# Gate bank freed by its silu, up bank by the product; half A's z transposes ahead of the router

## Chip, cores and metric

The kernel runs on all eight NeuronCores of one Trainium2 chip. Each core computes one batch row (512 tokens of 128 channels) and no core talks to another. The metric is the device time of the slowest core, in microseconds (us). All figures below are of core 4 of the profiled execution, the slowest one, where nothing else is said.

## What is computed

A linear attention layer, a mixture of experts (MoE), a spiking block (LIF neurons: R, K, V products, then a spiking feed-forward part) and the same MoE again, each with a residual. The change touches only the MoE and the seam from the first MoE to the spiking block:

```python
scores = xt @ Wg
ew, ei = jax.lax.top_k(scores, K)          # K = 2 of E = 8 experts
ew = jax.nn.softmax(ew, axis=-1)
combine = combine.at[jnp.arange(T)[:, None], ei].add(ew)
for e in range(E):
    h = jax.nn.silu(xt @ W1[e]) * (xt @ W3[e])      # hidden size 256
    out = out + combine[:, e:e + 1] * (h @ W2[e])
```

What follows the first MoE is `x + srwkv_forward(layernorm(x), ...)`: `z`, the normalised MoE output, is transposed and multiplied by Wr, Wk and Wv, and three chains of spiking steps run over the products.

## The kernel before

The 512 tokens of a core are two halves, A and B, of 256. Each MoE is run per half, which gives four units in the order A1, B1 (first MoE), A2, B2 (second). Every engine has its own instruction list, written out by hand, and works through it in order; semaphores tie the lists together.

**One unit.** `mixture` runs over the eight experts e. TensorE (PE) does for each expert two chunks c of 128 hidden channels: `up(u, e, c)` (line 403) fills two PSUM banks, `up_banks[c][0]` with the gate product (W1) and `up_banks[c][1]` with the up product (W3). Each bank takes three matmuls (`three`, line 320: lo by hi, hi by hi, hi by lo), each recorded as a weight load and a matmul, and the loads follow each other by some 0.12 us, so that a bank takes 0.35 us of PE and a chunk 0.70. The banks of chunk 0 are named up_a in the profile, those of chunk 1 up_b. ScalarE (ACT) applies silu to the gate bank (`silu_of`, line 725, signal `silu_done`), and VectorE (DVE) multiplies it with the up bank into `hidden` (`gate_product`, line 1196, signal `gated`). An expert later PE multiplies `hidden` with W2 (`down`, line 430). The result is weighted by `comb`, the combine weights, on DVE in A1 and B2 and on ACT in B1 and A2 (the units of `ASIDE`, where PE adds the weighted parts up in a bank, `add`, line 458).

**Bank reuse.** There are two banks for each chunk number. `up` waits at line 413 until the product of the same chunk number of the expert before is done, and only then starts to write either bank. ACT's `silu_of` waits for the same signal, as the `silu` tile is reused too.

**Routing.** After chunk 1 of expert 1, PE runs `router` (line 469): six matmuls of 8 columns. ACT copies the scores (line 740), DVE finds the two best (lines 1170 to 1183), ACT computes their weights by tanh (lines 744, 747), DVE makes `comb` (line 1193). In the units of `ASIDE` the scores lie in the bank of the down products, so that `down(u, 0)` also waits for the copy of the scores.

**The seam in B1.** At the end of A1, DVE finishes A's MoE output and its statistics, GpSimd (POOL) the reciprocal deviation, and DVE writes A's z (`z_norm`, tile `z_tok`, which the profile calls xn) after the product of expert 0, chunk 1 of B1. On PE, behind B1's router, `z_features(A)` (line 527) transposes z in two pieces into the bank `side0`, and `rkv_products(A)` (line 534) waits until ACT has copied it to `zT` (line 800; the profile calls it xnT) and does three products (lines 542 to 544). ACT copies them into `x_pair` in three steps behind the tanh weights (`rkv_fill`, line 802). DVE then starts A's chain of spiking steps (line 1273 first), 51 dependent steps of some 0.29 us that it does between the products of B1, with the thresholds of A's chain (line 1301), the last weighing of B1 and the statistics of B's z behind them.

**Order on the queues around the change.** PE in B1: up(0,0), up(0,1), up(1,0), up(1,1), router, z_features(A), rkv_products(A), down(0), up(2,0). ACT in B1: silu of (0,0), (0,1), (1,0), (1,1), scores copy, copy to zT, tanh, two weight copies, three fills, weighing of expert 0, silu of (2,0). SP only loads inputs and stores the output; POOL has one reciprocal deviation per half in this stretch. Between the MoEs, `keep_warm` runs matmuls that compute nothing (line 334).

Of the kernel before, what the change touches and what calls it, by code (L numbers as in the profile page):

```python
# [26 lines left out]
def build_program(nc, dram):  # L27
# [16 lines left out]
    CHUNKS = HID // P  # L44
# [22 lines left out]
    with ctx:  # L67
# [3 lines left out]
        def sem(name):  # L71
            return ctx.enter_context(nc.semaphore(name))
# [149 lines left out]
        s = namedtuple("Signals", signals)(*[sem(n) for n in signals])  # L222
# [11 lines left out]
        A, B = 0, 1  # L234
        UNITS = [Unit(m * HALVES + h, m, h) for m in range(MOES) for h in range(HALVES)]
        A1, B1, A2, B2 = UNITS
# [5 lines left out]
        def scores_bank(u):  # L242

            return down_bank if u in ASIDE else side1
# [28 lines left out]
        def tiles_of(h):  # L273
            return range(h * HT, (h + 1) * HT)

        def span(h):
            return slice(h * HN, (h + 1) * HN)
# [39 lines left out]
        def _(pe):  # L317
            mm, transpose = nc.tensor.matmul, nc.tensor.transpose

            def three(out, w_hi, w_lo, m_hi, m_lo):  # L320

                mm(out, w_lo, m_hi, start=True, stop=False)  # L322
                mm(out, w_hi, m_hi, start=False, stop=False)  # L323
                return mm(out, w_hi, m_lo, start=False, stop=True)  # L324
# [78 lines left out]
            def up(u, e, c):  # L403
                if u is A1 and c == 0:
                    pe.wait_ge(s.experts_hi_done, e // PER_GROUP + 1)
                    if e // PER_GROUP < DVE_GROUPS:
                        pe.wait_ge(s.dve_lo_done, e // PER_GROUP + 1)
                    else:
                        pe.wait_ge(s.pool_lo_done, e // PER_GROUP + 1 - DVE_GROUPS)
                n = (u.no * E + e) * CHUNKS + c  # L410
                if n >= CHUNKS:

                    pe.wait_ge(s.gated, n - CHUNKS + 1)
                hi, lo = x_hi[:, span(u.half)], x_lo[:, span(u.half)]
                banks = [up_banks[c][k][:, 0:HN] for k in range(2)]
                w_at = [slice(k * HID + c * P, k * HID + (c + 1) * P) for k in range(2)]
                if e == 0 and c == 0:

                    pe.wait_ge(of_half[u.half].hi_done, u.moe + 1)
                    for k in range(2):  # L420
                        mm(banks[k], experts_lo[:, e, w_at[k]], hi, start=True, stop=False)
                        mm(banks[k], experts_hi[:, e, w_at[k]], hi, start=False, stop=False)
                    pe.wait_ge(of_half[u.half].lo_done, u.moe + 1)
                    for k in range(2):
                        mm(banks[k], experts_hi[:, e, w_at[k]], lo, start=False, stop=True).then_inc(s.up_ready, 1)
                else:
                    for k in range(2):
                        three(banks[k], experts_hi[:, e, w_at[k]], experts_lo[:, e, w_at[k]], hi, lo).then_inc(s.up_ready, 1)

            def down(u, e):  # L430
# [27 lines left out]
            def add(u, e):  # L458

                where = sum_bank(u)[:, 0:HN]  # L460
                if e == 0:
                    if u is A2:
                        pe.wait_ge(of_half[A].d_filled, 1)
                    mm(where, ident, flat(part(res[u.moe], u.half)), start=True, stop=False)
                pe.wait_ge(s.scaled, scaled_before(u, e) + 1)
                mm(where, ident, flat(weighted[:, e % 2]), start=False, stop=(e == weighed_aside(u) - 1))\  # L466
                    .then_inc(s.weighed, 1)

            def router(u):
                pe.wait_ge(s.gate_split, 2)  # L470
                if u is B2:
                    pe.wait_ge(s.sum_copied, 2)
                if u in ASIDE:

                    pe.wait_ge(s.weighed, u.no * E)
                for n, j in enumerate(tiles_of(u.half)):
                    t = slice(j * P, (j + 1) * P)
                    at = SCORES.start + n * E
                    last = three(scores_bank(u)[:, at:at + E], x_hi[:, t], x_lo[:, t], gate_hi[:], gate_lo[:])
                last.then_inc(of_half[u.half].router_ps, 1)  # L480
# [9 lines left out]
            def mixture(u, before, beside):  # L490

                for e in range(E):
                    for c in range(CHUNKS):
                        up(u, e, c)
                        beside.get((e, c), nothing)()
                    if e == 1:
                        router(u)
                        beside.get((e, CHUNKS), nothing)()
                    if e:
                        down(u, e - 1)  # L500
                        if e > 1 and u in ASIDE:
                            add(u, e - 2)
                    beside.get(e, nothing)()
# [23 lines left out]
            def z_features(h):  # L527
                to = of_half[h]
                pe.wait_ge(to.z_done, 1)
                if h == A:  # L530
                    pe.wait_ge(of_half[B].lo_done, 1)
                transposes(side0, z_tok, tiles_of(h)).then_inc(to.zT_ps, 1)

            def rkv_products(h):
                to = of_half[h]
                pe.wait_ge(to.zT_done, 1)
                if h == A:
                    pe.wait_ge(s.lif_w_loaded, LIF_LOADS)
                else:
                    pe.wait_ge(of_half[A].rkv_filled, RKV)  # L540

                mm(side0[:, 0:HN], rkvo_w[:, 2], zT[:, span(h)], start=True, stop=True).then_inc(to.rkv_ps, 1)
                mm(side1[:, 0:HN], rkvo_w[:, 0], zT[:, span(h)], start=True, stop=True)
                mm(side1[:, HN:2 * HN], rkvo_w[:, 1], zT[:, span(h)], start=True, stop=True).then_inc(to.rkv_ps, 1)
# [80 lines left out]
            mixture(A1, None, {1: lambda: features(B1)})  # L625
            pe.wait_ge(of_half[B].lo_done, 1)
            last_down(A1)
            mixture(B1, A1, {(1, 2): lambda: (z_features(A), rkv_products(A))})
            add(B1, E - 2)
            down(B1, E - 1)  # L630
            pe.wait_ge(of_half[A].rkv_filled, RKV)
# [38 lines left out]
        def _(act):  # L670
# [63 lines left out]
                act.wait_ge(h.xT_ps, u.moe + 1)  # L734
                activation(x_hi[:, span(u.half)], side0[:, 0:HN], ACT.Copy).then_inc(h.hi_done, 1)

            def top_weights(u, between):
                h = of_half[u.half]
                act.wait_ge(h.router_ps, u.moe + 1)
                activation(flat(part(scores, u.half)), scores_bank(u)[:, SCORES], ACT.Copy).then_inc(h.scores_done, 1)  # L740
                between()

                act.wait_ge(h.lead_done, u.moe + 1)
                activation(part(lead_tanh, u.half), part(lead, u.half), ACT.Tanh, scale=0.5).then_inc(h.tanh_done, 1)
                act.wait_ge(h.tanh_done, u.moe + 1)
                for k in range(TOP):
                    last = activation(part(top_w[:, k], u.half), part(lead_tanh, u.half), ACT.Copy, scale=0.5 - k, bias=0.5)
                last.then_inc(h.top_done, 1)
# [18 lines left out]
            def mixture(u, beside):  # L767
                for e in range(E):
                    for c in range(CHUNKS):
                        silu_of(u, e, c)  # L770
                        beside.get((e, c), nothing)()
                    if e == 1:
                        top_weights(u, beside.get((e, CHUNKS), nothing))
                        beside.get((e, CHUNKS + 1), nothing)()
                    if u in ASIDE and e:
                        weigh(u, e - 1)
                    beside.get(e, nothing)()
                if weighed_aside(u) == E:
                    weigh(u, E - 1)
# [17 lines left out]
            def z_features(h):  # L797
                to = of_half[h]
                act.wait_ge(to.zT_ps, 1)
                activation(zT[:, span(h)], side0[:, 0:HN], ACT.Copy).then_inc(to.zT_done, 1)  # L800

            def rkv_fill(h):
                to = of_half[h]
                seg, lead = (SHORT, LEAD_A) if h == A else (LONG, LEAD_B)
                for k, bank, ready in ((2, side0[:, 0:HN], 1), (0, side1[:, 0:HN], 2), (1, side1[:, HN:2 * HN], 2)):
                    act.wait_ge(to.rkv_ps, ready)
                    activation(rkv_steps[h][:, k, :, lead:], bank.rearrange("p (s r) -> p r s", r=seg),
                               ACT.Identity, scale=HALF).then_inc(to.rkv_filled, 1)
# [44 lines left out]
            def out_fill(h):  # L853
# [4 lines left out]
            attention()  # L858
            features(A1)
            mixture(A1, {1: lambda: features(B1)})  # L860
            mixture(B1, {(1, 2): lambda: z_features(A), (1, 3): lambda: rkv_fill(A),
                         (2, 0): lambda: rkv_copy(A, 0), (3, 0): lambda: rkv_copy(A, 1), (4, 0): lambda: rkv_copy(A, 2),
                         5: lambda: [rkv_lead(k) for k in range(RKV)]})
            copy_sum(B1, acc)
# [695 lines left out]
```

## Time and profile before

| | us |
|---|---|
| median of 3 runs | 187.3 (187.19 to 187.37) |
| the profiled execution | 187.4 |
| its span, core 4 | 185.6 |
| spans of the eight cores | 184.5 to 185.6, core 5 185.4 |
| mean granted TensorE clock | 0.943 to 0.963 of full speed, core 4 0.954 |
| first and last work of A1, B1, A2, B2 | 22.9, 43.1, 131.8, 162.1, end 183.5 |

The profile is one execution. A time on a row is the start from the first instruction of the core, and the second number is the duration. PE has matmuls and weight loads as two lists (PE and PEld); the ends of matmuls are modelled, so distances are taken between starts of weight loads. What stands in brackets is the idle time of the engine ahead of the instruction and who ended it.

### The profile page before, as it was taken

The page shows a single profiled execution, that of the slowest core. Times are in us where ns is not written, and L with a number is a line of the kernel's source. Part 1 is how long each engine was busy: PE and PEld are TensorE (multiplying, and loading weights), DVE is VectorE, ACT ScalarE, POOL GpSimd, SP SyncE. Part 2 cuts the span into 40 slices and gives each one's busy share as a digit, 9 for nine tenths or more (in the row PEclk, how much of TensorE's full clock was granted, in tenths as well). Part 3 has the DMA queues.
Part 4 walks back from the last instruction along what each step waited for, and adds up shares of the span by engine and source line. Part 5 has one row for each costly group of instructions (what it writes and reads, how often), then busy time and mean ns, then how long its engine had stood idle before and what let it go on. Part 6 is the DMA issues. An engine that isn't in the chain of part 4 may idle for free.

```text
span 185.6 us, 3191 instructions; the slowest of 8 cores (184.5 to 185.6 us)
## 1 busy us (share of the span) xinstructions
PE 155.0 (84%) x1026; PEld 121.8 (66%) x1026; DVE 144.7 (78%) x579; ACT 69.6 (37%) x194; POOL 27.1 (15%) x59
## 2 busy tenths in 40 slices
PE   7989999999899997782077863597899999999993
PEld 2757599998899972531023442143799978899993
DVE  0788777667698898788999989999986896547663
ACT  3498334332666530616000074010235544454330
POOL 4205366702000003120000300003000002200000
PEclk9999999999999999999559999789789999999999
DMA  6898100000000000000000000000000000000000
GB/s 103 221 346 319 50 2 0 5 0 0 0 4 2 0 4 0 2 0 0 2 0 0 0 4 0 2 0 0 0 0 5 2 0 5 0 28 4 0 0 28
DMA packets 2817, 5.27 MB, mean 28 GB/s; under 512 B 368, under 2 KB 1648, under 8 KB 2672
## 3 DMA queue, kind: packets, MB, share of 16 engines
q1 hardware_dynamic: 2800, 5.06, 9.3%
q8 instruction: 8, 0.13, 0.3%
q14 instruction: 9, 0.07, 0.1%
HBM read 4.80 MB, written 0.26 MB: 27 GB/s over the span
## 4 chain that ended last, share of the span: by engine, by line
PE 51%; DVE 34%; issue 5%; ACT 5%; POOL 3%; POOLq 1%; DVEq 0%; ACTq 0%
PE down_bank L443 13%; DVE seg_v L1279 7%; DVE warm_u L1269 4%; PE up_a L322 4%; PE up_b L322 3%; PE up_b L323 3%; PE up_a L323 3%; PE up_a L324 3%; PE down_bank L334 3%; PE up_b L324 3%; DVE experts_f L1269 3%; PE side L466 3%; PE side L328 2%; DVE experts_lo L1091 1%; DVE hidden L1200 1%
## 5 line engine op out<-in xcount | busy, mean ns | idle before, releaser
L334 PE MATMUL down_bank<-warmer 128*128 128x512 bf16 x117 | 34.0, 435 | 10.5 <-DVE experts_f L1269 9.2
L443 PE MATMUL down_bank<-down_w,hidden 128*128 128x128 f32 x240 | 32.1, 277 | 1.0 <-DVE acc L1220 0.5
L443 PEld LDWEIGHTS down_bank<-down_w,hidden 128*128 128x128 f32 x240 | 29.4, 191 | 1.7 <-issue 1.1
L334 PEld LDWEIGHTS down_bank<-warmer 128*128 128x128 bf16 x117 | 12.2, 109 | 25.6 <-DVE experts_f L1269 9.6
L730 ACT ACTIVATE silu<-up_a 128x256 f32<-128x256 f32 x32 | 12.3, 384 | 23.9 <-PE up_a L324 18.9
L1279 DVE SCALAR_TENSOR_TENSOR seg_v<-warm_u 128x64 f32<-128x64 f32 (+2 forms) x88 | 19.3, 224 | 1.3
L322 PE MATMUL up_a<-x_hi,experts_lo 128*128 128x256 f32 x56 | 19.1, 341 | 0.5 <-DVE hidden L1200 0.5
L322 PE MATMUL up_b<-x_hi,experts_lo 128*128 128x256 f32 x64 | 18.7, 293 | 0.0
L323 PE MATMUL up_b<-x_hi,experts_hi 128*128 128x256 f32 x64 | 18.4, 287 | 0.0
L1200 DVE TENSOR_TENSOR hidden<-silu,up_a 128x256 f32<-128x256 f32 x32 | 13.3, 417 | 6.4 <-ACT silu L730 6.1
L324 PE MATMUL up_b<-x_lo,experts_hi 128*128 128x256 f32 x64 | 18.2, 284 | 0.0
L1200 DVE TENSOR_TENSOR hidden<-silu,up_b 128x256 f32<-128x256 f32 x32 | 13.4, 418 | 4.2 <-ACT silu L730 4.1
L323 PE MATMUL up_a<-x_hi,experts_hi 128*128 128x256 f32 x56 | 16.0, 286 | 0.0
L324 PE MATMUL up_a<-x_lo,experts_hi 128*128 128x256 f32 x56 | 16.0, 285 | 0.0
L730 ACT ACTIVATE silu<-up_b 128x256 f32<-128x256 f32 x32 | 12.3, 383 | 8.9 <-PE up_b L324 7.5
L759 ACT ACTIVATE weighted<-down_bank,comb 128x128 f32<-128x128 f32 x30 | 9.4, 363 | 11.7 <-PE down_bank L443 11.7
L322 PEld LDWEIGHTS up_b<-x_hi,experts_lo 128*128 128x128 f32 x64 | 12.5, 195 | 0.1
L323 PEld LDWEIGHTS up_b<-x_hi,experts_hi 128*128 128x128 f32 x64 | 12.5, 195 | 0.0
L324 PEld LDWEIGHTS up_b<-x_lo,experts_hi 128*128 128x128 f32 x64 | 12.5, 195 | 0.0
L1279 DVE SCALAR_TENSOR_TENSOR seg_v<-experts_f 128x64 f32<-128x64 f32 (+2 forms) x52 | 11.7, 224 | 0.9
L322 PEld LDWEIGHTS up_a<-x_hi,experts_lo 128*128 128x128 f32 x56 | 10.9, 194 | 1.3 <-DVE hidden L1200 0.7
L1269 DVE SCALAR_TENSOR_TENSOR warm_u<-seg_v,f_steps 128x64 f32<-128x64 f32 x50 | 11.1, 221 | 0.5
(243 smaller groups left out, 293.5 us busy)
## 6 DMA issues: line engine op xcount, KB each, us to landing
experts_f<-in_experts SPq DMA_DIRECT2D x4, 512.0 KB, 10.0
down_w<-in_down SPq DMA_DIRECT2D x1, 1024.0 KB, 11.5
x_tok<-in_x SPq DMA_DIRECT2D x1, 256.0 KB, 3.5
attn_w<-in_attn_w SPq DMA_DIRECT2D x1, 256.0 KB, 5.0
rkvo_w<-in_rkvo SPq DMA_DIRECT2D x1, 256.0 KB, 9.6
lif_w<-in_lif_w SPq DMA_DIRECT2D x1, 256.0 KB, 10.2
lif_f<-in_lif_w SPq DMA_DIRECT2D x1, 256.0 KB, 11.3
out_x<-moe_out SPq DMA_DIRECT2D x2, 128.0 KB, 2.0
```

The lines of the kernel that those rows point to most:

```text
L322: mm(out, w_lo, m_hi, start=True, stop=False)
L323: mm(out, w_hi, m_hi, start=False, stop=False)
L324: return mm(out, w_hi, m_lo, start=False, stop=True)
L328: last = transpose(bank[:, n * P:(n + 1) * P], src[:, j], ident)
L334: mm(bank[:], warmer[:, 0:P], warmer[:], start=True, stop=True)
L443: last = mm(down_bank[:, at * C:(at + 1) * C], hidden[:, e % 2, c, j * P:(j + 1) * P], down_w[:, e, c], start=(c == 0), stop=(c == CHUNKS ...
L466: mm(where, ident, flat(weighted[:, e % 2]), start=False, stop=(e == weighed_aside(u) - 1))\
L730: activation(silu[:, c, span(u.half)], up_banks[c][0][:, 0:HN], ACT.Silu).then_inc(s.silu_done, 1)
L759: last = activation(weighted[:, e % 2, at], down_bank[:, at * C:(at + 1) * C], ACT.Copy, scale=comb[:, j, e:e + 1])
L1200: v.tensor_tensor(hidden[:, e % 2, c, span(u.half)], silu[:, c, span(u.half)], up_banks[c][1][:, 0:HN], ALU.mult).then_inc(s.gated, 1)
L1269: done[n] = chain.did(v.scalar_tensor_tensor(u_i, seg_v[h][:, c:d, 0:count], HALF, x_i, ALU.mult, ALU.add))
L1279: done[n] = chain.did(v.scalar_tensor_tensor(seg_v[h][:, c:d, 0:count], u_i, V_TH, u_i, ALU.is_lt, ALU.mult))
```

## The change

In `up`, the one wait for the product becomes two: ahead of the gate bank (k = 0) a wait that the silu of the chunk two before is done, ahead of the up bank (k = 1) the old wait for its product. The count of the chunk is the same in both. ACT's and DVE's waits are unchanged. In B1, `z_features(A)` moves on PE from behind the router to ahead of it, and on ACT the copy to `zT` moves from behind the scores copy to ahead of the wait for the router. `rkv_products(A)` stays behind the router.

```diff
@@ up @@
                 n = (u.no * E + e) * CHUNKS + c
-                if n >= CHUNKS:
-                    pe.wait_ge(s.gated, n - CHUNKS + 1)
+                def bank_free(k):
+                    if n >= CHUNKS:
+                        pe.wait_ge((s.silu_done, s.gated)[k], n - CHUNKS + 1)
...
                     for k in range(2):
+                        bank_free(k)
                         mm(banks[k], experts_lo[:, e, w_at[k]], hi, start=True, stop=False)
...
                     for k in range(2):
+                        bank_free(k)
                         three(banks[k], ...).then_inc(s.up_ready, 1)
@@ PE, mixture @@
                     if e == 1:
+                        beside.get((e, "router"), nothing)()
                         router(u)
@@ PE @@
-            mixture(B1, A1, {(1, 2): lambda: (z_features(A), rkv_products(A))})
+            mixture(B1, A1, {(1, "router"): lambda: z_features(A), (1, 2): lambda: rkv_products(A)})
@@ ACT @@
-            def top_weights(u, between):
+            def top_weights(u, before, between):
                 h = of_half[u.half]
+                before()
                 act.wait_ge(h.router_ps, u.moe + 1)
...
-            mixture(B1, {(1, 2): lambda: z_features(A), (1, 3): lambda: rkv_fill(A),
+            mixture(B1, {(1, "router"): lambda: z_features(A), (1, 3): lambda: rkv_fill(A),
```

## Rows read from the trace of the kernel before

**Rows 1.** The page, part 1: engine, busy us, share of the span, instructions.

```profile
PE 155.0 (84%) x1026; PEld 121.8 (66%) x1026; DVE 144.7 (78%) x579; ACT 69.6 (37%) x194; POOL 27.1 (15%) x59
```

**Rows 2.** Chain that ended last, in order of time: start us, us, what.

```profile
45.10 0.39 PE up_a L322
...
47.69 0.39 ACT xnT L800
48.12 0.70 PE side L542 x2
...
65.10 0.39 ACT silu L730
```

**Rows 3.** Timeline, start of B1, weight loads: start, us, engine, line, what [idle before].

```profile
44.44 0.19 PEld L324 LDWEIGHTS up_b<-x_lo,experts_hi 128*128 128x128 f32 x1
...
45.10 0.19 PEld L322 LDWEIGHTS up_a<-x_hi,experts_lo 128*128 128x128 f32 x1 [0.48 <-DVE hidden L1200]
...
46.51 0.19 PEld L322 LDWEIGHTS down_bank<-gate_hi,x_lo 128*128 128x128 f32 x1
...
47.21 0.20 PEld L328 LDWEIGHTS side<-consts,xn 128*128 128x128 f32 x2
...
48.12 0.30 PEld L542 LDWEIGHTS side<-xnT,rkvo_w 128*128 128x128 f32 x2 [0.71 <-ACT xnT L800]
```

**Rows 4.** Timeline, start of B1, VectorE and ScalarE.

```profile
44.97 0.42 DVE L1200 TENSOR_TENSOR hidden<-silu,up_b 128x256 f32<-128x256 f32 x1
...
45.90 0.60 DVE L1078 TENSOR_SCALAR xn<-moe_out,ln_z_mv,ln_z_rstd 128x128 f32<-128x128 f32 x2 [0.52 <-POOL ln_z_rstd L908]
...
47.39 0.18 ACT L740 ACTIVATE scores<-down_bank 128x16 f32<-128x16 f32 x1 [0.53 <-PE down_bank L324]
...
47.69 0.38 ACT L800 ACTIVATE xnT<-side 128x256 f32<-128x256 f32 x1
...
48.31 0.30 ACT L747 ACTIVATE top_w<-lead_tanh 128x2 f32<-128x2 f32 x2
...
49.72 0.66 ACT L807 ACTIVATE x_pair<-side 128x256 f32<-128x256 f32 x2 [0.48 <-PE side L544]
...
50.42 0.26 DVE L1273 COPY warm_u<-x_pair 128x96 f32<-128x96 f32 x1 [1.24 <-ACT x_pair L807]
```

**Rows 5.** Timeline, VectorE: product of expert 2 and of expert 6 in B1.

```profile
52.35 0.41 DVE L1200 TENSOR_TENSOR hidden<-silu,up_a 128x256 f32<-128x256 f32 x1
...
62.88 0.42 DVE L1200 TENSOR_TENSOR hidden<-silu,up_a 128x256 f32<-128x256 f32 x1 [0.29 <-ACT silu L730]
```

**Rows 6.** Timeline, start of A1, VectorE and weight loads.

```profile
25.05 1.78 DVE L1078 TENSOR_SCALAR resn<-res,ln_res_mv,ln_res_rstd 128x128 f32<-128x128 f32 x2
...
29.82 0.97 PEld L443 LDWEIGHTS down_bank<-down_w,hidden 128*128 128x128 f32 x8 [0.37 <-issue]
```

**Rows 7.** Timeline of core 5, start of A2: weight load, then VectorE.

```profile
134.22 0.19 PEld L322 LDWEIGHTS up_a<-x_hi,experts_lo 128*128 128x128 f32 x1 [0.67 <-DVE hidden L1200]
...
136.71 0.41 DVE L1200 TENSOR_TENSOR hidden<-silu,up_b 128x256 f32<-128x256 f32 x1
137.04 0.23 DVE L1170 MAX8 best<-scores 128x8 f32<-128x8 f32 x2
```

**Rows 8.** Timeline, start of B2, weight loads and VectorE.

```profile
164.62 0.19 PEld L324 LDWEIGHTS up_a<-x_lo,experts_hi 128*128 128x128 f32 x1
...
164.89 0.19 PEld L322 LDWEIGHTS up_b<-x_hi,experts_lo 128*128 128x128 f32 x1
...
166.68 0.24 DVE L1170 MAX8 best<-scores 128x8 f32<-128x8 f32 x2 [0.29 <-ACT scores L740]
```

**Rows 9.** Timeline, A1, weight loads: between chunks 0 and 1 of one expert.

```profile
31.18 0.19 PEld L323 LDWEIGHTS up_a<-x_hi,experts_hi 128*128 128x128 f32 x1
...
31.29 0.19 PEld L324 LDWEIGHTS up_a<-x_lo,experts_hi 128*128 128x128 f32 x1
...
31.41 0.19 PEld L322 LDWEIGHTS up_b<-x_hi,experts_lo 128*128 128x128 f32 x1
```

More of the change, by code:

```diff
@@ L772, in mixture @@
                     if e == 1:
-                        top_weights(u, beside.get((e, CHUNKS), nothing))
+                        top_weights(u, beside.get((e, "router"), nothing), beside.get((e, CHUNKS), nothing))
                         beside.get((e, CHUNKS + 1), nothing)()
```

## The prediction

> **What bounds the kernel now.** I read the page first: PE is busy 84% of the span and DVE 78% [rows 1], so neither share settles anything, and the four MoE units have to be read as stages. The chain that ended last, in order of time, shows who carries each. In B1 it enters PE at 45.10 us by a matmul on a gate bank, passes to ACT's copy to zT at 47.69, returns to PE's first R/K/V product at 48.12, and stays on PE until the silu at 65.10, from where DVE carries on [rows 2]. So in B1 whatever brings the product at 48.12 forward is worth its full size, as long as DVE follows. The timeline then gives each wait of PE: 0.48 us of idle weight loads at 45.10 behind a product of DVE, and 0.71 at 48.12 behind the copy to zT [rows 3]. The starts of A1, A2 and B2 have the first kind of wait too [rows 6 to 8]; in the steady part of a unit there is none, as a down product of eight matmuls lies between two uses of a bank. After that I read only what waits behind each place.
>
> **The banks, price of one wait.** up(1,0) and up(1,1) of B1 are twelve matmuls, and their weight loads take 46.51 - 45.10 = 1.41 us [rows 3]: 0.117 each, 0.35 per bank of three, 0.70 per chunk. The change lets the three matmuls of the gate bank run while the product is still being made. At most 0.35 us can be won per stall, since the up bank still waits for the same product.
>
> **B1, up part.** Without a wait the load after 44.44 would start at 44.56, and it starts at 45.10 [rows 3]: 0.54 us late. With the change the gate bank runs 44.56 to 44.91, the up bank waits until 45.10 as before, and ends at 45.45. up(1,1) needs the product (0,1), done at 44.97 + 0.42 = 45.39 [rows 4], only at 45.80: no new stall. up(1,1) ends at 46.16 in place of 46.51: 0.35 us earlier.
>
> **B1, the moved transposes.** They need z, which DVE ends at 45.90 + 0.60 = 46.50, and which hangs on POOL's reciprocal deviation, not on PE [rows 4]. That moves by nothing. So PE arrives at 46.16, waits 0.40, and starts the transposes at 46.55, one signal of 0.05 behind z (as zT's end at 48.07 and the load at 48.12 [rows 3, 4]). This is a wait that takes the place of the one removed: the router, down(0) and all else on PE stand behind it. The transposes hold PE 0.20 [rows 3], and the router runs 46.75 to 47.45 (0.70, as 46.51 to 47.21 [rows 3]). ACT begins the copy 0.48 behind the first transpose (47.21 to 47.69 [rows 3, 4]), at 47.03, and ends it 0.38 later at 47.41; it is free then, as it was idle from 47.39 - 0.53 = 46.86 even before [rows 4]. The first product can start at 47.41 + 0.05 = 47.46, and PE is free at 47.45: both at once. Before it was 48.12. **B1 wins 0.65 us.** Note that the two edits overlap here: with the move alone PE comes at 46.51 and still waits for z until 46.55, which gives the same 0.65; with the banks alone only 0.35 is won.
>
> **What the move puts later.** The router's first load goes from 46.51 to 46.75, so the scores copy goes from 47.39 to 47.63 and with it all of the routing: the weight copies end at 48.85 in place of 48.61 [rows 4]. ACT's three fills wait behind these. Two back to back take 0.66 and one copy of the size 0.38 [rows 4], so a further one adds 0.28 and three take 0.94: they end at 49.80 in place of 50.38, and DVE's chain, at 50.42 before, starts at 49.84 [rows 4]: 0.58 us earlier, not 0.65. down(0) is not delayed, as it follows the products, at 48.65, and the scores are copied by 47.82. The missing 0.07 on DVE is caught up: DVE works without a gap at first and waits for silu again by expert 6, with 0.29 us idle [rows 5]. From the product of expert 2 at 52.35 to that of expert 6 at 62.88 are four experts in 10.53 us, 0.29 of it this last idle time [rows 5], so that at least 0.29 is there to absorb 0.07. So the 0.65 reaches the silu at 65.10, the thresholds and weighing behind it, and everything between the MoEs, which hangs on DVE's chains and shifts as a whole.
>
> **A1.** PE can start 0.35 earlier, but DVE holds two normalisations of 1.78 us and the routing behind them, and down(1) waits already at 29.82 for the weighing behind that routing [rows 6]. None of this is brought forward: PE only waits longer. Bounds: 0 (DVE decides) and 0.35 (the bank); I take 0, as the load at 29.82 shows the wait that takes over.
>
> **A2.** On core 5, PE waits 0.67 us at up(1,0), and the banks take 0.35 of it. But DVE has spiking steps between its products and no gap: the search for the best scores starts 0.33 after the last product, which is DVE's distance between operations without a wait [rows 7]. Bounds again 0 and 0.35; I take 0, as that row is of the place itself.
>
> **B2.** The load after 164.62 would be due at 164.74 and comes at 164.89 [rows 8]: 0.15 late for a product. The gate bank no longer waits, and the up bank is due at 165.09, after that product. DVE has 0.29 idle ahead of the search and is held by the scores [rows 8], so the routing and down(1), which waits for it, come 0.15 earlier. **B2 wins 0.15 us.** Bounds 0 and 0.15.
>
> **The cost of 62 more waits on PE.** Every chunk but the first two now has two waits. From a load without a wait to the next are 0.11 us (31.18 to 31.29), from there into chunk 1, with a wait long fulfilled, 0.12 (31.29 to 31.41) [rows 9]. So one costs 0 to 0.01; I take 0, since the loads inside a bank are 0.12 apart as often. The far bound is 62 x 0.01 = 0.62 us. The Trainium skill speaks against the change here: "Advanced Engine Details and Errata", Network/Comms, puts the reading of a semaphore by a sequencer at 50 to 100 ns. As an estimate from that page the 62 waits would cost 3.1 to 6.2 us and the time would be above 189; by the trace the row decides, and a fulfilled wait hides behind the queued loads.
>
> **Sum.** 0.65 + 0.15 = 0.80 us off the profiled execution of 187.4 is 186.6. The median of the runs shown is 187.3, 0.1 lower, so the forecast is **186.5 us** (0.4% faster), with an own range of 186.3 to 186.7.
>
> **Rivals.**
> - *Less arrives: DVE decides in both places.* Then the end of B1 moves by the 0.58 of the chain's start, and B2's routing is held by DVE's products, so nothing is won there: 187.3 - 0.58 = 186.7. For it: DVE carries the chain from 65.10 on [rows 2]. Against: its idle 0.29 at 62.88 and 0.29 ahead of B2's search [rows 5, 8]. 13%.
> - *z comes late, or the route is the bound.* POOL's work or the normalisation takes up to 0.5 us more when both engines are at it (0.89 per normalisation in A1 against 0.30 here [rows 4, 6]); then the head of PE's queue waits until 47.05, and only 0.15 + 0.15 is won: 187.0. Against: the order on DVE and POOL is unchanged. 8%.
> - *More arrives than I let through.* Part of the 0.35 of A1 or A2 gets past DVE: 187.3 - 1.15 to 1.50, about 186.0. Against: both places show DVE without a gap. 6%.
> - *Slower: the waits themselves cost.* Each of the 62 sits in front of a bank in a stretch where PE is the bound. From 0.80 / 62 = 0.013 us each the gain is gone; at 0.03 each the time is 187.3 - 0.8 + 1.9 = 188.4. That is the mechanism that the page would have. Against: [rows 9]. 6%.
> - My forecast has 67%.
>
> **Chances.** About 0.2% (0.4 us) is what a measurement of this kernel can tell from no change, so faster means below 186.9. The forecast, DVE in both places and the more than hoped give 0.86; z late is within 0.2% of before (0.08); the waits are slower (0.06). The range reaches to both near rivals and takes in half of the waits' far bound: 186.1 to 187.0.
>
> **What the trace after would show.** Right: in B1 the gate bank of up(1,0) follows without a gap and its up bank waits; a new wait of about 0.4 us ahead of the transposes, ended by xn; the first product directly behind the router, at 47.4 to 47.5; the scores copy at 47.6; the chain's first step near 49.84; the silu of expert 7 at 64.45; in A1 and A2 down(1) with a wait about 0.35 longer; B2 about 0.15 shorter in itself. Wrong: distances of more than 0.12 at fulfilled waits, an end of B1 that has moved less than its first product, or a different phase of the granted clock between the MoEs that moves all cores, which I have no row to expect.

## The result and the profile after

| | before | after |
|---|---|---|
| median of the comparison, us | 187.3 (187.04 to 187.47) | 186.5 (186.34 to 186.69) |
| ratio | | 0.996, 95% interval 0.9947 to 0.9973 |
| profiled execution, us | 187.4 | 186.5 |
| its span, us | 185.6 (core 4) | 184.7 (core 0) |
| spans of the eight cores | 184.5 to 185.6 | 183.6 to 184.7 |
| granted clock, mean per core | 0.943 to 0.963 | 0.942 to 0.963 |

The forecast was 186.5, and 186.51 was measured. The interval excludes that nothing changed, and also a gain of more than 0.53%. First the page of the changed kernel, beside [rows 1]: engine, busy us, share of the span, instructions.

```profile
PE 155.4 (84%) x1026; PEld 121.9 (66%) x1026; DVE 144.6 (78%) x579; ACT 69.5 (38%) x194; POOL 27.1 (15%) x59
```

No engine does less work. The 0.8 us are waiting time, so they have to be found in the timeline. Core 0 after and core 4 before are not equally far when B1 starts: `xn`, which no part of the change touches, is at 46.11 here and at 45.90 in [rows 4]. All times of core 0 have to be read with 0.21 taken off. The start of B1, weight loads of core 0 after (start, us, engine, line, what, [idle before]), beside [rows 3]:

```profile
44.65 0.19 PEld L324 LDWEIGHTS up_b<-x_lo,experts_hi 128*128 128x128 f32 x1
44.77 0.19 PEld L322 LDWEIGHTS up_a<-x_hi,experts_lo 128*128 128x128 f32 x1
...
45.31 0.19 PEld L322 LDWEIGHTS up_a<-x_hi,experts_lo 128*128 128x128 f32 x1
...
46.25 0.19 PEld L324 LDWEIGHTS up_b<-x_lo,experts_hi 128*128 128x128 f32 x1
46.77 0.20 PEld L328 LDWEIGHTS side<-consts,xn 128*128 128x128 f32 x2 [0.33 <-DVE xn L1084]
46.94 0.19 PEld L322 LDWEIGHTS down_bank<-gate_hi,x_lo 128*128 128x128 f32 x1
...
47.68 0.30 PEld L547 LDWEIGHTS side<-xnT,rkvo_w 128*128 128x128 f32 x2
```

The gate bank of up(1,0) follows at 44.77 without a gap, and its up bank starts at 45.31, where both banks started before (45.10 + 0.21). The new wait stands ahead of the transposes, ended by `xn`: after 46.25 the next load would be due at 46.37 and comes at 46.77, 0.40 late. The first R/K/V product follows the router with no wait at 47.68. Less the 0.21 that is 47.47, where 48.12 was.

The other engines at the same place, DVE and ACT of core 0 after, beside [rows 4]:

```profile
46.11 0.60 DVE L1084 TENSOR_SCALAR xn<-moe_out,ln_z_mv,ln_z_rstd 128x128 f32<-128x128 f32 x2 [0.52 <-POOL ln_z_rstd L914]
...
47.24 0.38 ACT L806 ACTIVATE xnT<-side 128x256 f32<-128x256 f32 x1 [0.53 <-PE side L328]
47.81 0.18 ACT L746 ACTIVATE scores<-down_bank 128x16 f32<-128x16 f32 x1 [0.18 <-PE down_bank L324]
...
48.73 0.30 ACT L753 ACTIVATE top_w<-lead_tanh 128x2 f32<-128x2 f32 x2
48.93 1.01 ACT L813 ACTIVATE x_pair<-side 128x256 f32<-128x256 f32 x3
...
49.98 0.25 DVE L1279 COPY warm_u<-x_pair 128x96 f32<-128x96 f32 x1 [0.38 <-ACT x_pair L813]
```

The copy to zT is now ahead of the scores copy, which is 0.21 later than before (47.81 - 0.21 - 47.39). The three fills are one block directly behind the tanh weights, and the chain starts at 49.77 (less the offset) where it was 50.42. The end of B1, in the chain of core 0 that ended last, in order of time (start, us, what), beside [rows 2]:

```profile
46.37 0.35 DVE xn L1084
...
46.77 0.44 PE side L328 x2
...
47.77 0.60 PE side L547 x2
...
64.66 0.39 ACT silu L735
```

The path enters PE from DVE's `xn` now, not from a bank's wait. The silu of expert 7 is at 64.66 - 0.21 = 64.45, against 65.10: 0.65 earlier.

A1, core 1 after, which starts A1 0.33 earlier (`up(0,0)` at 22.59, before 22.92), beside [rows 6]:

```profile
29.50 0.97 PEld L447 LDWEIGHTS down_bank<-down_w,hidden 128*128 128x128 f32 x8 [0.80 <-issue]
```

down(1) comes 6.91 behind the start of the unit, as before (29.82 - 22.92 = 6.90), with 0.80 of idle time ahead of it in place of 0.37. That is 0.43 more, where about 0.35 was forecast. The bank's wait of A1 itself stood at up(1,0), weight loads of core 4 before:

```profile
24.21 0.19 PEld L324 LDWEIGHTS up_b<-x_lo,experts_hi 128*128 128x128 f32 x1
24.77 0.19 PEld L322 LDWEIGHTS up_a<-x_hi,experts_lo 128*128 128x128 f32 x1 [0.37 <-issue]
```

The load is due at 24.33 and comes 0.44 late. A2, core 2 after, weight loads, then VectorE, beside [rows 7]:

```profile
133.29 0.19 PEld L322 LDWEIGHTS up_a<-x_hi,experts_lo 128*128 128x128 f32 x1 [0.38 <-DVE hidden L1206]
...
138.88 0.97 PEld L447 LDWEIGHTS down_bank<-down_w,hidden 128*128 128x128 f32 x8 [0.70 <-issue]
```

```profile
135.78 0.41 DVE L1206 TENSOR_TENSOR hidden<-silu,up_b 128x256 f32<-128x256 f32 x1
136.11 0.23 DVE L1176 MAX8 best<-scores 128x8 f32<-128x8 f32 x2
```

Here too down(1) waits longer, by 0.35: its idle time was 0.35 on core 5 before. The search still follows the last product by 0.33 with no idle time. The gain of the banks was eaten in both places, as [rows 6, 7] had it. B2, core 0 after, weight loads, then VectorE, beside [rows 8]:

```profile
164.02 0.19 PEld L322 LDWEIGHTS up_b<-x_hi,experts_lo 128*128 128x128 f32 x1
...
164.73 0.19 PEld L322 LDWEIGHTS side<-gate_hi,x_lo 128*128 128x128 f32 x1
```

```profile
165.82 0.24 DVE L1176 MAX8 best<-scores 128x8 f32<-128x8 f32 x2 [0.29 <-ACT scores L746]
```

The loads run through at 0.12, and the search keeps its 0.29 behind the scores.

### The profile page after: what moved, and what is told of

Same layout as the page of the kernel before. It is cut to its first block, busy times and chain, and to the rows that moved or that the text cites. A ratio compares the mean times of both kernels' runs of the same rounds, so it can differ in the third digit from the quotient of the medians.

```text
span 184.7 us, 3191 instructions; the slowest of 8 cores (183.6 to 184.7 us)
## 1 busy us (share of the span) xinstructions
PE 155.4 (84%) x1026; PEld 121.9 (66%) x1026; DVE 144.6 (78%) x579; ACT 69.5 (38%) x194; POOL 27.1 (15%) x59
## 4 chain that ended last, share of the span: by engine, by line
PE 49%; DVE 34%; issue 6%; ACT 4%; POOL 4%; POOLq 1%; DVEq 0%; ACTq 0%
PE down_bank L447 12%; DVE seg_v L1285 7%; PE down_bank L334 4%; DVE warm_u L1275 4%; DVE experts_f L1275 4%; PE up_b L323 3%; PE up_b L324 3%; PE up_b L322 3%; PE up_a L322 3%; PE up_a L324 3%; PE up_a L323 3%; PE side L470 3%; PE side L328 2%; DVE hidden L1206 2%; DVE experts_lo L1097 1%
## 5 line engine op out<-in xcount | busy, mean ns | idle before, releaser
L323 PEld LDWEIGHTS up_b<-x_hi,experts_hi 128*128 128x128 f32 x64 | 12.0, 188 | 0.0
L1226 DVE SCALAR_TENSOR_TENSOR acc<-down_bank,comb,acc 128x128 f32<-128x128 f32 x24 | 7.3, 346 | 5.0 <-PE down_bank L447 5.0
```

What stands on the lines that cost most here:

```text
L1226: ins = v.scalar_tensor_tensor(target[:, j], bank[:, 0:C], comb[:, j, e:e + 1], source[:, j], ALU.mult, ALU.add)
```

## How the experiments are read

Single times differ by 0.2 us or more between executions, so each kernel is read by landmarks too. They are starts of instructions (the end is where the last weighing of B2 ends), counted from the start of A's z statistics, the last work of A1 on DVE (44.19 on core 0 after), ahead of all that the change does in B1. Within a kernel they agree to some 0.1 us, up to A's thresholds to 0.03. Each is the median over the cores that nothing slows in A2 or just ahead of it, such as a lower clock (5 to 8 of 8); "A1" is the way from up(0,0) of A1 to those statistics.

| kernel | time | A1 | first product | chain | A's thresholds | A2 features | A2 down(1) | B2 features | B2 first weighing | end |
|---|---|---|---|---|---|---|---|---|---|---|
| before | 187.3 | 21.06 | 4.14 | 6.44 | 24.72 | 86.86 | 95.58 | 116.26 | 123.92 | 138.79 |
| after | 186.51 | 21.05 | 3.49 | 5.79 | 24.08 | 86.19 | 94.91 | 115.58 | 123.10 | 137.95 |
| banks_alone | 187.06 | 21.05 | 3.79 | 6.09 | 24.37 | 86.48 | 95.20 | 115.88 | 123.40 | 138.25 |
| move_alone | 186.62 | 21.07 | 3.51 | 5.80 | 24.09 | 86.21 | 94.92 | 115.61 | 123.28 | 138.13 |
| banks_in_A_only | 187.25 | 21.06 | 4.15 | 6.44 | 24.74 | 86.84 | 95.56 | 116.23 | 123.90 | 138.76 |
| two_more_waits | 186.35 | 21.07 | 3.49 | 5.79 | 24.07 | 86.18 | 94.89 | 115.57 | 123.09 | 137.94 |
| z_late | 187.78 | 21.07 | 4.46 | 6.76 | 25.05 | 87.20 | 95.92 | 116.61 | 124.12 | 138.97 |
| down_first | 186.37 | 21.07 | 4.04 | 6.34 | 23.98 | 86.11 | 94.82 | 115.50 | 123.03 | 137.88 |
| steps_behind_route | 186.27 | 21.06 | 3.49 | 5.79 | 24.08 | 86.20 | 94.53 | 115.20 | 122.72 | 137.58 |
| norm_late | 186.30 | 20.77 | 3.49 | 5.79 | 24.08 | 86.21 | 94.93 | 115.61 | 123.14 | 137.99 |
| norm_and_steps | 185.85 | 20.76 | 3.49 | 5.79 | 24.07 | 86.16 | 94.50 | 115.17 | 122.70 | 137.55 |
| all_three | 185.74 | 20.76 | 4.04 | 6.34 | 23.98 | 86.08 | 94.41 | 115.09 | 122.61 | 137.45 |
| all_three_one_wait | 187.35 | 21.18 | 4.39 | 6.69 | 24.69 | 86.80 | 95.49 | 116.16 | 123.82 | 138.68 |
| norm_and_steps_one_wait | 186.73 | 21.20 | 3.50 | 5.80 | 24.08 | 86.22 | 94.91 | 115.58 | 123.25 | 138.12 |

The rows of before and after alone split the gain: 0.65 at the first product and 0.64 at A's thresholds; 0.67 at A2's features and at its down(1), so A2 gives nothing; 0.68 at B2's features and 0.82 at its first weighing, so B2 gives 0.14; 0.84 at the end.

## The two parts apart

**banks_alone.** The changed kernel with z's transposes and their copy back behind the router and the scores:

```diff
-            mixture(B1, A1, {(1, "router"): lambda: z_features(A), (1, 2): lambda: rkv_products(A)})
+            mixture(B1, A1, {(1, 2): lambda: (z_features(A), rkv_products(A))})
```

> The two waits of the banks in all four units, and the z transposes left behind the router. Theory (the gate bank goes ahead by 0.35 us per stall, DVE swallows it in A1 and A2): against the kernel before, B1's first product 0.35 earlier counted from A's z statistics, the scores copy 0.35 earlier, the end of B1 0.35 earlier, B2 0.15 to 0.19, so 187.3 - 0.50 to 0.54 = 186.8. Rival 'the two edits add up, they don't overlap': the banks would then be worth what the whole is short of the move, 0.78 - 0.65 = 0.13, so 187.15.

187.06 (ratio 0.9989, 0.9968 to 1.001), where 186.8 was expected, and inconclusive by time alone. The landmarks decide: product, chain and thresholds of A are all 0.35 earlier than before, and the end 0.54 (0.35 of B1, 0.03 more by A2's features, 0.14 of B2). So a bank of three matmuls is worth its 0.35 where PE is the bound.

**move_alone.** The changed kernel with one wait for both banks:

```diff
-                        pe.wait_ge((s.silu_done, s.gated)[k], n - CHUNKS + 1)
+                        if k == 0:
+                            pe.wait_ge(s.gated, n - CHUNKS + 1)
```

> Only the z transposes and their copy go ahead of the router; each chunk has its single wait for the product again. Theory (z, done at a time of its own, decides when the transposes start, whether PE comes at 46.16 or 46.51): B1's first product 0.64 to 0.65 us earlier than before, with a wait of some 0.05 ahead of the transposes in place of 0.40; A1, A2 and B2 as before; 187.3 - 0.65 = 186.65. Rival 'the edits add up': the first product only 0.30 earlier, 187.0.

186.62 (ratio 0.9963, 0.995 to 0.9975). The first product is at 3.51, 0.02 from the kernel with both parts. This is its start of B1, weight loads of core 0:

```profile
46.40 0.19 PEld L324 LDWEIGHTS up_b<-x_lo,experts_hi 128*128 128x128 f32 x1
46.56 0.21 PEld L328 LDWEIGHTS side<-consts,xn 128*128 128x128 f32 x2
```

The twelve matmuls end 0.35 later than with the banks free, and the wait for z takes up just that: 0.04 of it is left (46.56 in place of 46.52). The parts overlap, 0.35 and 0.63 making 0.65 together. B2 is as before (7.67 from its features to the first weighing, before 7.66, after 7.52): its gain is the banks' alone.

**banks_in_A_only.** The two waits apart only in A1 and A2, z behind the router:

```diff
+                        pe.wait_ge((s.silu_done if u in (A1, A2) else s.gated, s.gated)[k], n - CHUNKS + 1)
```

> The gate bank waits for its silu only in units A1 and A2; B1 and B2 wait for the product in both banks, and the transposes stay behind the router. Theory (DVE's dense work and the routing behind it decide in A1 and A2): PE's routing up to 0.35 earlier in both, but down(1) starts where it did before, and the time is 187.3 within 0.05. Rival (part of it gets past DVE): down(1) of A1 or A2 earlier by up to 0.35 each, 186.6 to 186.95.

187.25 (0.9993, 0.9984 to 1.0002), and every landmark within 0.03 of before. Inside A2 PE is earlier: down(0), not in the table, comes at 92.48 in place of 92.86, and down(1) is then where it was. So it is shown, and not only read off a wait, that the banks bring nothing in A1 and A2.

## The rivals: the price of a wait, and z

**two_more_waits.** Two further waits, both long fulfilled, ahead of each of the 124 banks that have one:

```diff
+                        pe.wait_ge(s.x_loaded, 16)
+                        pe.wait_ge(s.experts_hi_done, 1)
                         pe.wait_ge((s.silu_done, s.gated)[k], n - CHUNKS + 1)
```

> The changed kernel with two more waits ahead of each of the 124 banks, on semaphores that were fulfilled long before (the loads of x, the first split of the weights): 248 more waits on PE. Theory (a fulfilled wait hides behind the queued loads): distances between weight loads stay at 0.117, 186.5 within 0.2. Rival by which a wait costs 0.05 to 0.1 us of PE: up to 10 us longer, 196 and more; one at 0.01 us each: 189.0.

186.35 (0.9945, 0.993 to 0.9959), all landmarks as after. Weight loads of core 1 in A1, across the border from one bank to the next and from chunk 0 to chunk 1, where three waits stand now:

```profile
30.68 0.19 PEld L324 LDWEIGHTS up_a<-x_lo,experts_hi 128*128 128x128 f32 x1
30.80 0.19 PEld L322 LDWEIGHTS up_a<-x_hi,experts_lo 128*128 128x128 f32 x1
...
31.04 0.19 PEld L324 LDWEIGHTS up_a<-x_lo,experts_hi 128*128 128x128 f32 x1
31.16 0.19 PEld L322 LDWEIGHTS up_b<-x_hi,experts_lo 128*128 128x128 f32 x1
```

The loads are 0.12 apart across every one of these waits. The 248 extra waits add nothing to the time, so the rival that ended slower is out: at 0.03 us each they would have cost 7.4 us. They do cost something where PE stands and waits for the product. Core 1 at up(1,0) of B1, the product on DVE, then the first load of the up bank:

```profile
44.43 0.39 DVE L1208 TENSOR_TENSOR hidden<-silu,up_a 128x256 f32<-128x256 f32 x1
```

```profile
44.93 0.19 PEld L322 LDWEIGHTS up_a<-x_hi,experts_lo 128*128 128x128 f32 x1 [0.18 <-issue]
```

From the end of the product to the load are 0.11 us here (44.82 to 44.93), and 0.05 in the changed kernel (45.26 to 45.31 on core 0). The medians at up(1,0) of A1, B1 and A2 are 0.12 against 0.05. It is swallowed there by the same waits that swallow the banks' gain. The Trainium skill ("Advanced Engine Details and Errata", Network/Comms) has 50 to 100 ns for a semaphore read. As an estimate from that page the 248 waits would cost 12 to 25 us, more than the 10 that the rival above gives them. The measurement decides: no cost shows between queued loads, and 0.07 for the two of them where PE stands.

**z_late.** A's z on DVE behind the products of expert 1, two products later:

```diff
-            mixture(B1, {(0, 1): lambda: z_norm(A),
+            mixture(B1, {(1, 1): lambda: z_norm(A),
```

> The changed kernel with DVE's normalisation of A's z one product later still: behind the product of (1,1) of B1 in place of (0,1), where it would end some 0.97 us later. Theory (z alone decides when PE goes on): the transposes, router and first product, the chain and the end of B1 0.97 later each, 187.45, slower than the kernel before, although nothing was added. Rival (something else, such as the copy or the routing, has hidden slack): less than 0.5 later, below 187.0.

187.78 (1.0043, 1.0015 to 1.0071), slower than before, where 187.45 was expected. Its `xn` starts 0.98 later, and the rest follows one to one: product +0.97, A's thresholds +0.97, end +1.02. Weight loads of core 0:

```profile
45.71 0.19 PEld L324 LDWEIGHTS up_b<-x_lo,experts_hi 128*128 128x128 f32 x1
47.19 0.20 PEld L328 LDWEIGHTS side<-consts,xn 128*128 128x128 f32 x2 [1.30 <-DVE xn L1084]
```

So in the changed kernel z decides when B1 goes on, and a later z costs its full delay. How much an earlier z would bring was not run; PE is ready for it 0.40 earlier. With the transposes at the head of the queue, every engine behind PE pays for a late z. The rival *z comes late* had the right mechanism and price; what it lacked was the delay, as z comes 1.92 behind the statistics before and after.

## What ends the wait next

**down_first.** down(0) of B1 fills PE's wait for z; the wait for the scores copy, which it no longer needs in B1, stays for A2:

```diff
-                if e == 0 and u in ASIDE:
+                if e == 0 and u is A2:
...
-                        down(u, e - 1)
+                        if (u, e) != (B1, 1):
+                            down(u, e - 1)
...
-{(1, "router"): lambda: z_features(A), ...
+{(1, "router"): lambda: (down(B1, 0), z_features(A)), ...
```

> The changed kernel with B1's down(0) ahead of the z transposes, so that it fills the new wait of 0.40 us; its wait for the scores copy goes, as the router now comes behind it. Theory (the wait for z costs PE 0.40 and nothing behind it decides): up(2,0) of B1 0.40 earlier than in the changed kernel; the first product 0.49 later, the scores copy and the start of DVE's chain 0.50 later; DVE then needs to catch up 0.9, does some 0.28 per expert at most five times, and is short by 0.1: the end of B1 0.25 to 0.40 earlier, 186.1 to 186.25. Rival (DVE's chain decides once it starts later): the end of B1 0.5 later, 187.0.

186.37 (0.995, 0.9933 to 0.9966), where 186.1 to 186.25 was expected. The first product and the chain are 0.55 later than after, and A's thresholds are 0.10 earlier. So DVE makes up 0.65. In the changed kernel it idles 0.18 and 0.28 ahead of two products, and these idle times are gone. Each is worth 0.08 more than it shows, as a product without a wait starts 0.08 before the record of the step ahead ends; together that is 0.62. DVE, then ACT, then weight loads of core 0:

```profile
50.31 0.25 DVE L1280 COPY warm_u<-x_pair 128x96 f32<-128x96 f32 x1 [0.38 <-ACT x_pair L814]
...
62.13 0.42 DVE L1207 TENSOR_TENSOR hidden<-silu,up_a 128x256 f32<-128x256 f32 x1
```

```profile
50.16 0.63 ACT L766 ACTIVATE weighted<-down_bank,comb 128x128 f32<-128x128 f32 x2
...
61.72 0.38 ACT L736 ACTIVATE silu<-up_a 128x256 f32<-128x256 f32 x1
```

```profile
50.91 0.97 PEld L447 LDWEIGHTS down_bank<-down_w,hidden 128*128 128x128 f32 x8
```

DVE has caught up at expert 6: its product at 62.13 starts 0.03 behind the end of its silu (62.10), as in the changed kernel. So DVE does not hold the end of B1 here either; the silus of PE's banks do, and they are only 0.10 earlier. PE loses the rest on the way. It starts up(2,0) 0.44 earlier than in the changed kernel, but down(1) has to wait for ACT's weighing of expert 0, which comes behind the late fills: it is due at 50.71 and starts at 50.91, 0.12 behind the end of the weighing (50.79). Another 0.09 goes as the loads of up(2,0), now right behind the R/K/V products, start further apart. That leaves 0.16 (6.93 behind the statistics, 7.09 after), and at expert 3 another 0.05 is lost, where the up bank waits for DVE's late product.

**steps_behind_route.** In A2, three of the spiking steps go behind the routing:

```diff
-                        if (e, c) != (1, CHUNKS - 1):
+                        if (e, c) != (1, CHUNKS - 1) and (u, e, c) != (A2, 1, 0):
                             meanwhile(3)
...
-                        meanwhile(3)
+                        meanwhile(6 if u is A2 else 3)
```

> The changed kernel with three of the spiking steps that DVE does in A2 moved from behind the product of (1,0) to behind the routing. Theory (in A2 the 0.35 of the banks stops at DVE, whose dense work delays the search for the best scores): the search starts 0.40 earlier, now held by the scores, down(1) of A2 0.40 earlier; 186.1 if all behind follows, 186.5 if DVE's steps decide later on. Rival (the scores or ACT hold the routing): down(1) where it is in the changed kernel, 186.5.

186.27 (0.9942, 0.9925 to 0.9958). A2's down(1) is 0.38 earlier, and the end 0.37. DVE of core 0:

```profile
135.80 0.42 DVE L1206 TENSOR_TENSOR hidden<-silu,up_b 128x256 f32<-128x256 f32 x1
136.39 0.24 DVE L1176 MAX8 best<-scores 128x8 f32<-128x8 f32 x2 [0.17 <-ACT scores L746]
```

The search now waits 0.17 for the scores: PE has become the limit of the routing, where DVE was.

**norm_late.** The input normalisation for B1 and its transposes go from the start of A1 to its end:

```diff
-            mixture(A1, {0: lambda: norm_in(B1), (2, 1): lambda: split_in(B1)})
+            mixture(A1, {5: lambda: norm_in(B1), (7, 0): lambda: split_in(B1)})
...
-            mixture(A1, {1: lambda: features(B1)})
+            mixture(A1, {6: lambda: features(B1)})
```

> The changed kernel with DVE's normalisation of B's input in A1 moved from behind expert 0 to behind expert 5 (its transposes on PE and its copy on ACT behind expert 6, the low parts on DVE behind (7,0)). Theory (in A1 this normalisation of 1.78 us is what swallowed the banks' 0.35 and more): down(1) of A1 0.5 earlier than in the kernel before, less 0.2 for two transposes that now lie in PE's dense part: 186.2. Rival (ACT and the routing hold down(1) anyway): down(1) within 0.1 of where it was, and the transposes cost 0.2: 186.7.

186.30 (0.9942, 0.9925 to 0.9958). down(1) of A1 is 6.38 behind the start of the unit in place of 6.90; the statistics are 0.28 earlier, as the transposes now take 0.23 in a stretch where PE has no gap. PE still idles 0.48 ahead of down(1), so it was not the two transposes on PE but DVE that held A1.

## Added up, and the banks again

**norm_and_steps** and **all_three** put the edits of these runs together on the changed kernel: norm_late with steps_behind_route, then down_first as well.

> Made of the changed kernel (186.5): both edits that shortened A1 and A2 in runs of their own, together: B1's input norm and transposes late in A1, and three of the spiking steps of A2 behind the routing. My theory: the two shorten different stretches that shift as a whole, so the gains add: -0.29 ahead of A's z statistics, -0.37 at A2's down(1), measured from A's z statistics, and 186.5 - 0.29 - 0.38 = 185.8. Rival: an earlier wait somewhere between absorbs one of them: then 186.1 to 186.3.

> Made of the changed kernel (186.5): the two edits of the run with norm and steps, and B1's down(0) ahead of half A's z transposes, which brought 0.10 alone. Theory: the three lie in different stretches and add up: 186.5 - 0.29 - 0.38 - 0.10 = 185.7. Rival: nothing more than the two give (185.8), if the 0.10 of B1 was DVE slack that the earlier A1 uses up. Landmarks from A's z statistics tell: A's thresholds at 23.97, A2's down(1) at 94.9 - 0.10 - 0.37 = 94.4.

185.85 (0.9913, 0.9888 to 0.9938) and 185.74 (0.9898, 0.9859 to 0.9938). The landmarks add: 0.29 in A1, 0.41 at A2's down(1), and 0.09 more at A's thresholds with down(0) first. The combined kernel is the fastest here, 0.8 us under the changed one and 1.6 under before.

**all_three_one_wait.** The combined kernel with one wait for both banks, the diff of move_alone.

> Made of the combined kernel: only the bank edit undone, so that both banks wait for the product again. It asks whether the bank edit, which brought nothing in A1 and A2 because DVE decided there, brings its 0.35 where DVE no longer has the norm and the steps ahead of the routing. Theory (DVE decided before, and the bank gain of 0.35 was hidden behind it): without the edit the way from A1's first product to its down(1) and from A2's features to its down(1) is up to 0.35 longer each, and B2 0.15: 185.7 + 0.15 to 0.85 = 185.9 to 186.6. Rival (DVE is the limit there still, as the products themselves hold it): both unchanged, only B2's 0.15 lost, and in B1 up to 0.35, as there down(0) is ahead of the transposes and z no longer hides the banks: 185.9 to 186.2, with A1 and A2 within 0.05 of the combined kernel.

187.35 (1.0011, 0.998 to 1.0042): as slow as before, and 1.61 above the combined kernel. Both expectations were too low: the first ended at 186.6 and had nothing for B1, the rival had up to 0.35 for B1 and nothing for A1 and A2. By the landmarks the bank edit is worth 0.42 in A1, 0.72 in B1, 0.36 in A2 (8.69 from its features to down(1), against 8.33) and 0.14 in B2. It had been worth 0 in A1 and A2, and is now worth the whole bank there, since DVE no longer stands behind it. In A1, weight loads of core 2 and then of core 4 of norm_late:

```profile
23.79 0.19 PEld L324 LDWEIGHTS up_b<-x_lo,experts_hi 128*128 128x128 f32 x1
24.35 0.19 PEld L322 LDWEIGHTS up_a<-x_hi,experts_lo 128*128 128x128 f32 x1 [0.37 <-issue]
```

```profile
23.89 0.19 PEld L324 LDWEIGHTS up_b<-x_lo,experts_hi 128*128 128x128 f32 x1
24.01 0.19 PEld L322 LDWEIGHTS up_a<-x_hi,experts_lo 128*128 128x128 f32 x1
...
24.39 0.19 PEld L322 LDWEIGHTS up_a<-x_hi,experts_lo 128*128 128x128 f32 x1
```

With one wait the load after 23.79 is 0.44 late; with two the gate bank has none of it, and the up bank comes 0.03 late. That is more than the 0.35 of the bank. With one wait, the load comes 0.12 behind the end of the product; there this wait stands behind two others, for the split weights. With two waits it stands alone ahead of the up bank, and the load comes 0.05 behind. In B1 the surprise was larger. Half of the 0.72 is lost at once, as the rival had it: the first product is at 4.39 in place of 4.04. The other 0.36 goes between down(1) and down(2). Weight loads of core 2 with one wait, at expert 3, chunks 0 and 1:

```profile
52.77 0.19 PEld L322 LDWEIGHTS up_a<-x_hi,experts_lo 128*128 128x128 f32 x1 [0.18 <-DVE hidden L1208]
...
53.86 0.19 PEld L322 LDWEIGHTS up_b<-x_hi,experts_lo 128*128 128x128 f32 x1 [0.32 <-DVE hidden L1208]
```

In this stretch neither the kernel before nor the one after has such a wait. With down(0) drawn ahead, PE comes to expert 3 sooner behind the first R/K/V product, as no down(0) lies between them, while DVE has the product of expert 2 behind steps of the chain. PE idles 0.18 + 0.32 us there, and can use this time only if the gate bank is free. In the combined kernel the same chunk 1 has its gate bank without a wait, weight loads of core 5:

```profile
52.57 0.19 PEld L322 LDWEIGHTS up_b<-x_hi,experts_lo 128*128 128x128 f32 x1
...
52.80 0.19 PEld L324 LDWEIGHTS up_b<-x_lo,experts_hi 128*128 128x128 f32 x1
53.00 0.19 PEld L322 LDWEIGHTS up_b<-x_hi,experts_lo 128*128 128x128 f32 x1
```

Only its up bank waits, 0.08 (53.00 where 52.92 was due).

**norm_and_steps_one_wait** asks whether down(0) is the reason.

> Made of the run with norm and steps (185.85): only the bank edit undone, down(0) of B1 in its old place. In the combined kernel undoing it cost 0.41 in A1, 0.71 in B1, 0.34 in A2 and 0.15 in B2. Theory: the 0.71 of B1 came only because down(0) stood ahead of the transposes; with it behind them the wait for z hides the banks again and B1 costs 0 (as the move alone did), so 185.85 + 0.41 + 0.34 + 0.15 = 186.75. Rival: the steady stalls of PE for a product in B1 (up to 0.32 each at expert 3) come of the banks alone, then B1 costs 0.35 or more here too and the time is 187.1 or above. A's thresholds, measured from A's z statistics, tell it: 24.07 to 24.10 by the theory, 24.4 and later by the rival.

186.73 (0.9974, 0.9952 to 0.9995), against 186.75 expected. A's thresholds are at 24.08, where they are with the banks free, so in B1 the bank edit costs nothing to undo; A1 loses 0.44, A2 0.35, B2 0.14. The 0.72 of B1 belongs to down(0) ahead of the transposes.

## Why the prediction was right, point by point

- **B1's place of 0.35** [rows 3]: shown by banks_alone, 0.35 at product, chain and thresholds. As a bound for any such wait ("at most 0.35") it did not hold: A1's is worth 0.42 to 0.44 once nothing swallows it.
- **Wait for z, 0.40**: 0.40 in the timeline, and z_late shows that a later z delays all of B1 by its full size. The overlap of the two edits is shown by move_alone.
- **First product 47.46, scores 47.63, silu 64.45**: 47.47, 47.60 and 64.45 with the offset off.
- **Chain at 49.84, 0.07 of the 0.65 missing and caught up**: this step missed. The chain starts at 49.77, the whole 0.65 earlier, and nothing is left to catch up. The mis-sized term is the fills' start: I let them begin when the record of the weight copies ends (49.03 on core 0), and they begin 0.10 before it, at 48.93. The three together take 1.01 where I had 0.94. The end of B1 is the same by either way.
- **A1 and A2 give 0** [rows 6, 7]: shown by banks_in_A_only, and the reason by the runs that move DVE's work away. The 0.35 of the rival "more arrives" is real, but it only appears once DVE's work has been moved (the two runs with one wait). Two readings of rows were off without harm. [rows 6] show no bank wait of A1; it is the load at 24.77 above. And the steady part of a unit has one: on core 5 before, up(7,0) of A2 waits 0.25 at 157.09. It is gone after, and A2 is no shorter by it (29.40 from its features to B2's in both).
- **B2 gives 0.15** [rows 8]: 0.14, absent in move_alone, there in banks_alone.
- **Waits at 0** [rows 9]: shown with 248 more between queued loads, where a wait is long fulfilled. Ahead of a wait that is still open two of them cost 0.07, which is swallowed at each such place of this kernel.
- **Sum**: 0.80 was written down, 0.84 is the difference of the landmarks at the end and 0.8 that of the medians. The remaining 0.04 lies before A2's features (0.03) and in rounding. In the first of A2's up parts 0.06 is won and swallowed by A2: the old kernel asked for the product ahead of x, the new one asks for x first. The load comes 0.11 behind the end of ACT's copy of x before, and 0.05 behind it in every other kernel here.
- *DVE decides in both places* had B1 at 0.58 and B2 at 0. B2's 0.14 refutes the second. The 0.65 of B1 does not refute the first by itself, as the 0.58 was the chain's start, and this too came 0.65 earlier. down_first does: there the chain starts 0.55 later, and B1 ends 0.10 earlier.

## What to carry to other kernels

When an engine waits for one thing ahead of a group of instructions, see which of them really needs it: a fulfilled wait between queued loads cost nothing here, and each instruction that can pass ahead is worth its own duration where the engine is the bound. Ask of every stage who decides there, as the same edit was worth 0 in A1 and 0.42 after another engine's work had been moved away; its value can't be read from the kernel in which another engine is late. And an order that fills one wait (down(0) ahead of z) can take the cover from another, some 6 us behind it.

## What was not expected of the hardware

- A queued instruction starts before the record of the one ahead ends: ACT's fills at 48.93 behind weight copies recorded until 49.03. For a sum of many short steps distances between starts are the better unit.
- An open wait costs more when it stands behind another one. Where TensorE's next load had the open wait alone or first, it came 0.05 behind the end of the producer; where the open wait stood behind others, even fulfilled ones, 0.11 to 0.12 (up(1,0) of A1 before, up(0,0) of A2 before, and up(1,0) of A1, B1 and A2 in two_more_waits). Why is not shown.
- In single cores A2 starts at the lower of the clock's two levels, in 9 of the 14 profiles. Granted clock of core 4 and of core 5 before (window, PE busy, instructions, clock, DMA share, GB/s):

```profile
128.00:131.00 3.00, 1.18 (x7) 1.00 0.00 0
131.00:134.00 3.00, 3.00 (x17) 0.72 0.00 0
```

```profile
128.00:131.00 3.00, 1.37 (x7) 1.00 0.00 0
131.00:134.00 3.00, 2.66 (x17) 1.00 0.00 0
```

  On core 4, after a stretch of 3 us in which PE was busy for 1.18, the mean granted clock falls to 0.72 and A2 takes some 0.5 us longer (its end at 139.24 where the other cores have 138.79). Core 5, busy for 1.37, keeps the full clock; but core 2, busy for 1.18 too, also keeps it, so what tells them apart stays open. After the change cores 1 and 5 are those with the lower clock, with 0.4 us.
